# Eight gathers ahead of GpSimd's pause instead of six, in an 8-core embedding and interaction tower

## The diff under test

Eight gathers are issued ahead of the pause instead of six, and seven behind it instead of nine; the pause waits for four groups of lookups instead of three. The first two warm matmuls wait for the eighth and ninth gather (`gathered[7]`, `gathered[8]`) where they waited for the ninth and tenth, and the third, still behind the thirteenth, is 128 columns wide where it was 256.

```diff
-GATHERS_AHEAD = 6
-ANSWERED = 3
+GATHERS_AHEAD = 8
+ANSWERED = 4
...
-WARM_ROWS = (9, 10)
+WARM_ROWS = (8, 9)
...
             pe.wait_ge(gathered[12], 16)
-            warm(1, y_ps[:, 0, :], 2 * H)
+            warm(1, y_ps[:, 0, :])
```

## The program it belongs to

```python
e = stack([tbl_f[ids[:, f]] for f in range(39)], axis=1)   # 1024 x 39 x 16; tables of 1000 to 125000 rows
def _cin_layer(X0, Xi, W, b):                              # H = 128, three layers, fp32
    Wr = W.reshape(H, F0_, Fi)
    return einsum('hjk,bjd,bkd->bhd', Wr, X0, Xi) + b[None, :, None]
z = concatenate([Xi.sum(axis=2) for each of the three layers], axis=1)
h = maximum(concatenate([z, dense_ctx], axis=1) @ W_top1 + b_top1, 0)
h = maximum(h @ W_top2 + b_top2, 0)
y = h @ W_top3                                             # 1024 x 1
```

## Baseline

| | us |
|---|---|
| median of 3 runs | 200.04 (199.33 to 200.45) |
| the profiled execution | 199.57 |
| its span, slowest core (core 2) | 197.8 |
| spans of the eight cores | 195.5 to 197.8 |
| mean granted TensorE clock, cores 0 to 7 | 0.983 0.983 0.983 0.983 0.974 0.974 0.991 0.983 |
| TensorE busy | 185.7 (94%) |
| VectorE, ScalarE, GpSimd busy | 148.3, 102.0, 133.4 |

### One profiled run, no edit

How to read it: one execution, slowest core, us unless ns; L and a number is a source line. 1 busy time by engine, 2 the same in 40 slices (tenths; PEclk the granted TensorE clock), 3 DMA queues, 4 the chain that set the end, 5 groups by cost and what they waited for, 6 DMA issues and landing times.

```text
span 197.8 us, 2944 instructions; the slowest of 8 cores (195.5 to 197.8 us)
## 1 busy us (share of the span) xinstructions
PE 185.7 (94%) x844; PEld 142.3 (72%) x844; DVE 148.3 (75%) x458; ACT 102.0 (52%) x325; POOL 133.4 (67%) x144
## 2 busy tenths in 40 slices
PE   6893599999998999999999999999999999999995
PEld 2692278785646777777867777787888888887994
DVE  6769114189968989897998999799989989984001
ACT  5714319364433654565655636575566566693011
POOL 4737799958626586768877585888778788883000
PEclk9999697999999999999999999999999999999999
DMA  6999101788727800009993000000000000000000
GB/s 112 262 341 338 34 2 47 191 199 220 180 74 157 183 10 2 3 13 201 327 319 127 2 3 0 0 0 0 0 5 0 0 0 2 0 5 2 0 0 3
DMA packets 4879, 16.63 MB, mean 84 GB/s; under 512 B 1504, under 2 KB 2066, under 8 KB 4383
## 3 DMA queue, kind: packets, MB, share of 16 engines
q1 hardware_dynamic: 3950, 16.23, 29.8%
q0 software_dynamic: 480, 0.12, 0.8%
q10 hardware_dynamic: 432, 0.07, 0.2%
HBM read 16.00 MB, written 0.43 MB: 83 GB/s over the span
## 4 chain that ended last, share of the span: by engine, by line
PE 88%; DVE 5%; issue 3%; DMA 2%; POOL 1%; ACT 0%
PE y_ps L874 17%; PE y_ps L878 17%; PE y_ps L875 17%; PE x_ps L847 11%; PE y_ps L929 5%; PE g_ps L889 4%; PE y_ps L753 4%; DVE acc L719 3%; PE y_ps L837 2%; PE y_ps L781 2%; DMA l_right<-in_tbl,ids_sb 2%; PE y_ps L765 1%; PE y_ps L809 1%; POOL l_right L425 1%; DVE products L678 1%
## 5 line engine op out<-in xcount | busy, mean ns | idle before, releaser
L543 ACT ACTIVATE scaled<-y_ps,x_t 128x128 f32<-128x128 f32 x256 | 73.1, 370 | 58.9 <-PE y_ps L878 58.2
L719 DVE SCALAR_TENSOR_TENSOR acc<-y_ps,x_t,acc 128x128 f32<-128x128 f32 x336 | 93.1, 340 | 9.8 <-PE y_ps L878 9.5
L457 POOL TENSOR_TENSOR scaled<-scaled 128x512 f32<-128x512 f32 x48 | 62.0, 1291 | 32.6 <-ACT scaled L543 31.4
L874 PE MATMUL y_ps<-w_hi,x_hi 128*128 128x512 f32 (+1 forms) x160 | 74.1, 463 | 0.4 <-ACT x_hi L533 0.3
L878 PE MATMUL y_ps<-w_hi,x_lo 128*128 128x512 f32 (+1 forms) x160 | 61.8, 387 | 0.5 <-DVE x_lo L684 0.5
L875 PE MATMUL y_ps<-w_lo,x_hi 128*128 128x512 f32 (+1 forms) x160 | 61.8, 386 | 0.0
L874 PEld LDWEIGHTS y_ps<-w_hi,x_hi 128*128 128x128 f32 x160 | 30.1, 188 | 11.1 <-issue 2.7
L875 PEld LDWEIGHTS y_ps<-w_lo,x_hi 128*128 128x128 f32 x160 | 30.1, 188 | 10.1 <-issue 4.8
L878 PEld LDWEIGHTS y_ps<-w_hi,x_lo 128*128 128x128 f32 x160 | 30.0, 188 | 7.1 <-DVE x_lo L684 1.2
L847 PE MATMUL x_ps<-products,w_sb 117*128 117x512 f32 (+1 forms) x56 | 26.0, 545 | 0.8 <-DVE products L678 0.7
L678 DVE TENSOR_TENSOR products<-l_left,l_right 117x512 f32<-117x512 f32 (+1 forms) x28 | 24.9, 891 | 0.0
(11 more groups left out here) (126 smaller groups left out, 161.1 us busy)
## 6 DMA issues: line engine op xcount, KB each, us to landing
l_right<-x_rows SPq DMA_DIRECT2D x6, 546.0 KB
w_sb<-in_w SPq DMA_DIRECT2D x1, 2496.0 KB, 15.3
g_sb<-in_w SPq DMA_DIRECT2D x2, 512.0 KB
l_right<-x_rows SPq DMA_DIRECT2D x3, 312.0 KB
l_right<-x_rows SPq DMA_DIRECT2D x3, 273.0 KB
g_sb<-in_w SPq DMA_DIRECT2D x1, 768.0 KB
x_place<-in_wt SPq DMA_DIRECT2D x1, 768.0 KB, 7.9
g_sb<-in_w SPq DMA_DIRECT2D x1, 704.0 KB
```

What stands on the lines that cost most here:

```text
L457: nc.gpsimd.tensor_tensor(total, total, scaled[:, k, n, :], ALU.add).then_inc(pool_step, 1)
L543: end = nc.scalar.activation(scaled[:, g % 2, i, m * H:(m + 1) * H], y_ps[:, (NBANK * g + n) % YRING, m * H:(m + 1) * H], ACT.Copy, scale= ...
L719: nc.vector.scalar_tensor_tensor(into, y, x, into, ALU.mult, ALU.add).then_inc(stepped, 1)
L874: mm(out, hi, w1_hi[:, cols], start=True, stop=False)
```

## A guess before measuring

The prediction took TensorE to bound the kernel from about 26 us, waiting before that for the last gather. Saving 2.5 us less 0.9 gave 200.04 - 1.6 = 198.4 us; allowing for differing cores, 198.6 us, range 197.4 to 200.3.

## Measured

The kernel now needs 1.4% more time.

The kernel became slower: 202.83 us (202.35 to 203.98, 6 runs) against 200.25 us, a ratio of 1.0145 with a 95% interval of 1.0111 to 1.0180. The profiled execution took 203.98 us. All ratios here leave out the runs in which the cores of one die ran over 1% longer at a lower granted clock, or which took over 1.5% more than the kernel's fastest run, so they are not the quotients of the medians.

A forecast was written before the change was run, and what follows sets the result against it.

The forecast's parts named there:

- The warm matmuls should stay off the path: Ahead of the turns: the three warm matmuls, the first ones released earlier and the last narrower, were to add nothing.
- The way to the other side: Turns and layer 0: every core at half clock after the shorter warm stretch, costing 2 us and more; 200.6 us, chance 0.14.
- The gain by the gathers, 1.6 us: GpSimd's gathers: the fifteenth starts at 22.0 instead of 23.62 us, a gain of 1.6 us.
- two gathers saved: GpSimd's gathers: the seventh and eighth run inside the old pause, saving 2.5 us at 1.25 us each.
- the longer wait for lookups: GpSimd's pause: the fourth group of lookups is answered about 0.9 us behind the third, taking 0.9 us off the gain.
- The release by the fourth group of lookups: End of GpSimd's pause: the ninth gather waits for the fourth group and starts at about 14.5 us.
- TensorE waits for the last gather: Before about 26 us: TensorE waits for the fifteenth gather, its first turn beginning 2.55 us after that gather starts.
- The rest moves as a block: Work behind the gathers: no new wait expected, everything moves earlier together, giving 198.4 us before the allowance for differing cores.

## Looking back

### Why the prediction was wrong

The prediction forecast a gain and a time of 198.6 us, in a range of 197.4 to 200.3; the kernel took 202.83 us.

The main cause of the outcome is the change to the three warm matmuls (matmuls on zeros that TensorE runs while it waits for gathers): the first two are released by the eighth and ninth gather where they waited for the ninth and tenth, and the third is half as wide. On the cores that end last, TensorE then stays at half clock until 37 or 38 us, deep in layer 0, where in the profile of before it had come back by 30.4 us on every core. The kernel before with nothing changed but these warm matmuls takes 203.66 us, ratio 1.0144 (1.0115 to 1.0173), the same as the full change's 1.0145. The new order of the gathers with the old warm matmuls takes 200.27 us, ratio 0.9984 (0.9963 to 1.0005). How much of this is the release and how much the width stays open: with only the release put back, ten runs took 199.31 to 203.47 us, half of them 202.83 or more.

**"The warm matmuls should stay off the path": wrong, and this is the step that failed.** The prediction let them start earlier and be narrower, and put the effect at nothing. But they also bear on the clock of the work behind them. Before, the three stood as one block of 4.52 us on core 3, and the full clock was back in the stretch from 26 to 28 us, with the first turns. After, they are 1.10 us at 19.32 and 2.50 us at 21.70, and the clock stayed at half until 38 us. The stage from the first turns of the embeddings to the first turn of x0 took 14.02 us where it had taken 9.10. What in them decides it is not shown: on core 5 after, the idle stretches are only 0.25 and 0.53 us, and the clock came back at 36.4 us all the same.

**The way to the other side was named and priced too low.** The prediction's rival was just this: the warm stretch no longer brings the clock back before the turns. Its price was 2 us, read from a core of before (core 5) that got the full clock at 30 us, and its time 200.6 us. That core's stage took 10.59 us against 9.10 on core 3, 1.5 us more; the core it was compared with, core 2, lost the clock again behind the stretch that was read, at 31.9 us, and its stage took 10.44. On the slowest core after, the half clock lasted to 38 us and cost 4.92 us in this stage. The price was that of a loss up to 30 us, and nothing in the prediction allowed for a longer one. I gave this way 14%, while the trace of before gave a sign that the recovery hung on those matmuls: on six of eight cores the clock rose between 1.0 us before the end of their block and 0.3 us behind it. The Trainium skill's page "TensorE: Matmul & The Clock Gate" says in the section "What's actually happening" that the default state is throttled and activity releases the throttle. By that rule a change of when TensorE is active is a change of its clock. The trace agrees in so far as changed warm matmuls alone moved the clock's return; that the profile counts TensorE as busy was not enough, as core 3 was busy from 26 to 38 us at half clock.

**The gain by the gathers, 1.6 us, was the slowest core's and not the kernel's.** The prediction counted two gathers saved less the longer wait for lookups. On core 2 the fifteenth gather did start 1.36 us earlier, but there the old pause was 3.17 us, the longest of all; on the others it was 1.54 to 3.04 us. The fifteenth gather of core 0 went from 22.25 only to 22.18 us, and on cores 1, 3 and 7 it started 0.28 to 0.49 us later than before. The release by the fourth group of lookups came at 13.1 to 15.6 us where I had put it at 14.5, later on four cores: on core 3 the ninth gather started at 15.61, though the fourth group's last matmul ended at 14.49.

**"TensorE waits for the last gather" was true of two cores of eight at most.** On core 2 of before, which I read, 0.24 us of idle time stands ahead of the turns (the profile names no gather as its end), and on core 6 it is 0.56 us. On the other six the turns followed the last warm matmul with no idle time: there the warm matmuls at half clock ended after the last gather had landed, and an earlier gather alone gains nothing. With the old warm matmuls kept, the new gathers measured between 0.4% faster and no change.

**"The rest moves as a block": right only for the long middle.** The stages at both ends of it did not move, they grew. From the first turn of x0 to the z3 matmuls core 3 took 145.25 us before and 145.42 after.

**Not foreseen:** a second stretch at half clock in the z3 matmuls near the end, at 180 to 190 us, which took 10.57 to 10.60 us in place of 8.97 on three cores after (1, 3 and 6), on none before, and on one core in the profile of each of the four other kernels. It is 1.63 of core 3's 5.50 us. Whether the change makes it more frequent, by shifting when this stretch comes, I did not try.

### What to carry to other kernels

How a matmul on zeros that nothing reads is placed can be worth more than the wait beside it: where TensorE idles ahead of a chain of small matmuls, look in every core's granted clock for what brought it back to full speed, and price a changed release of that work by the stage behind it, not by its own duration. The time of an 8-core kernel is that of its slowest core, so price the clock by the most affected core and not by the mean: with this change the mean time at half clock grew by 3.7 us (8.4 to 12.1), that of the most affected core by 6.8 (12.4 to 19.2). And read who waits on all cores before costing a saving: here six of eight cores went from the warm matmuls straight into the turns.

### What the runs showed of the hardware

- A TensorE that the profile shows as busy did not get the full clock back for 12 us. On core 3 after, it was busy 2.00 of every 2 us from 26 to 38 us (transposes of the embeddings, spreads of 39 partitions, layer-0 matmuls of 256 columns) at a granted clock of 0.50.
- The same stretch can lose it: with nine warm matmuls back to back, TensorE busy from 16.0 to 23.9 us and the clock at 1.00 at 24 to 26 us, core 0 idled 1.00 us, began the turns and fell to 0.50 while it did them. Of all the cores of that kernel only core 2 kept it through the turns and layer 0, with 1.19 us of idle time ahead of them, and it lost the clock at 180 to 185 us (0.66).
- The length of the idle time does not tell by itself when the clock comes back: after the change it came back at 38.2 us on core 3 with 1.27 and 1.14 us idle, at 36.4 on core 5 with 0.25 and 0.53, and at 30.1 on core 2 with 1.47, 1.53 and 0.29; before, on core 4, at 30.4 with none. What in the work decides it, the runs do not isolate: no run changed the size of the turns.
- The same program falls differently on different cores: in the kernel with only the new warm matmuls cores 0, 2 and 4 had a clock of 0.949 (201.3 to 201.8 us) and cores 1 and 6 one of 0.983 (197.9 and 197.3 us).
